# A transformer block with adaptive layer norm on eight cores: where the norm, the modulation and the values are computed

### What is the reference?

```python
mod = (silu(c) @ wmod).reshape(1, 6, 1, 1024)        # c: 1x1024, wmod: 1024 x 6144
sa, ca, ga, sb, cb, gb = (mod[:, i] for i in range(6))
ga, gb = (sign(g) * maximum(abs(g), 0.25) for g in (ga, gb))
h = layernorm(x) * (1 + ca) + sa                     # x: 2048 tokens x 1024
q, k, v = h @ Wq, h @ Wk, h @ Wv                     # 32 query heads, 8 key/value heads of 32
x = x + ga * (causal_softmax(rope(q) rope(k)^T / sqrt(32)) v) @ Wo
h = layernorm(x) * (1 + cb) + sb
y1 = h @ Wg + h @ g_lora_a @ g_lora_b                # Wg, Wu, Wd: 4-bit codes with one scale in 64
y2 = h @ Wu + h @ u_lora_a @ u_lora_b
x3 = relu(y1) * y2                                   # 2752 wide
x = x + gb * (x3 @ Wd + x3 @ d_lora_a @ d_lora_b)
```

### What does the change do?

- Keys and values are computed from raw tokens that the host hands over turned (features on partitions). The factor (1 + ca) and the mean's part go into the weights (`wkc`), the inverse deviation is multiplied in afterwards (a row spread by a matmul for keys, a column for values), and the part of sa is added as a bias, to keys before the rotation and to values at the end of attention.
- The queries alone still use a modulated `h`, made from block 0; half of them are computed after the blocks.
- The modulation is summed by one multiply-and-accumulate of VectorE for each tile (tiles with features on partitions); 8 tiles stand ahead of block 0, 18 fall in the blocks, 22 in the groups of attention. GpSimd computes nothing of it and issues its loads.
- The values stay on chip, with one column of ones for each head in place of 32.
- Output projection, second norm, feed-forward output and result have features on partitions. The norm's sums are matmuls; it starts when the projection of all 256 tokens is finished.

The diff, cut to its core:

```diff
-COLUMN_MODS = (SA, CA, SB, CB)
-MOD_TILES = [m * KD + t for m in (SA, CA, SB, CB, GA, GB) for t in range(KD)]
-EARLY_MODS = 2 * KD
-COLUMN_TILES = 4 * KD
-LATE_MODS = len(MOD_TILES) - EARLY_MODS
-MODS_PER_BLOCK = LATE_MODS // NBLK
...
+MOD_ORDER = (CA, SA, GA, SB, CB, GB)
+MOD_TILES = [m * KD + t for m in MOD_ORDER for t in range(KD)]
+FIRST_MODS = KD
+MOD_RING = 4
+MODS_OF_BLOCK = (0, 0, 0, 2, 2, 2, 2, 2)
+MODS_OF_GROUP = (3, 3, 3, 3, 3, 3, 2, 2)
+assert 2 * KD + sum(MODS_OF_BLOCK) + sum(MODS_OF_GROUP) == len(MOD_TILES)
...
+                def load_xt(b):
+                    if b >= 2:
+                        sp.wait_ge(v_done, b - 1)
+                    if b == 2:
+                        sp.wait_ge(mean_bc_used, 1)
+                    sp.dma_start(xt[b % 2][:], xt_d[b]).then_inc(xt_in[b % 2], DMA)
 
                 def load_trig(b):
...
+                for pair in range(KD // 2):
+                    sp.wait_ge(y_ready, pair + 1)
+                    sp.dma_start(out_d.rearrange("(j p) t -> p j t", p=P)[:, 2 * pair:2 * pair + 2, :], x1[:, 2 * pair:2 * pair + 2, :]).then_inc(y_out, DMA)
...
+                def load_mods(tiles):
+
+                    for i in tiles:
+                        if i >= FIRST_MODS + MOD_RING:
+                            pool.wait_ge(mod_summed, i - MOD_RING + 1)
+                        slot = (i - FIRST_MODS) % MOD_RING
+                        pool.dma_start(wm[slot][:], wmod_d[MOD_TILES[i]]).then_inc(wm_in[slot], DMA)
+
...
                 def copy_v(b):
 
                     act.wait_ge(v_done, b + 1)
-                    if b >= 2:
-                        act.wait_ge(v_out[b % 2], DMA * v_stores_before(b))
-                    last = act.activation(v_st[b % 2][:, 0, :], v_ps[:, 0:DKV], ACT.Copy)
+                    act.wait_ge(r_ready, b + 1)
+                    heads = [v_ps[b % 2][:, t * DKV:(t + 1) * DKV].rearrange("p (g d) -> p g d", d=HD) for t in range(2)]
+                    act.activation(v_fix[:, b, :, 0:HD], heads[0], ACT.Copy, scale=r_c[:, b, 0:1])
                     if b == 0:
-                        last = act.activation(v_st[b % 2][:, 1, :], v_ps[:, DKV:2 * DKV], ACT.Copy)
+                        last = act.activation(v_fix[:, NFIX - 1, :, 0:HD], heads[1], ACT.Copy, scale=r_c[:, b, 1:2])
                     else:
                         for m in range(2):
-                            last = act.activation(v_st[b % 2][:, 1 + m, :], v_ps[:, DKV:2 * DKV], ACT.Identity, scale=vmask[:, m, b - 1:b])
+                            last = act.activation(v_var[:, b - 1, :, m * HIGH_V:m * HIGH_V + HD], heads[1], ACT.Copy, scale=r_mask[:, b, m:m + 1])
                     last.then_inc(v_copied, 1)
...
-                def modulate_own(t):
-
-                    act.wait_ge(n2_turned, t + 1)
-                    for k in range(KD):
-                        last = act.activation(h2[:, k, t * P:(t + 1) * P], wide_ps[t][:, k, :], ACT.Identity,
-                                              scale=mod_c[:, 3, k:k + 1], bias=mod_c[:, 2, k:k + 1])
-                    last.then_inc(h2_ready, 1)
-
                 lines(ahead(units_before_x1, 0))
-                root(NBLK, slice(0, 1))
+                act.activation(work[:, 3, :], vmask[:, 0, 0:2], ACT.Sqrt)
+                for j in range(KD):
+                    act.wait_ge(centred, j + 1)
+                    act.activation(squares[:, j, :], h2[:, j, :], ACT.Square).then_inc(squared, 1)
+                root(NBLK)
+                for j in range(KD):
+                    act.wait_ge(n2_ready, j + 1)
+                    act.activation(h2[:, j, :], h2[:, j, :], ACT.Identity, scale=mod_c[:, CB, j:j + 1], bias=mod_c[:, SB, j:j + 1]).then_inc(h2_ready, 1)
                 lines(ahead(units_before_x1, 1))
-                modulate_own(0)
-                root(NBLK + 1, slice(1, 2))
-                modulate_own(1)
                 units = ahead(units_of_step, 0)
...
-                def sum_early(i):
-
-                    w = wm[i % WM_RING]
-                    dve.wait_ge(wm_in[i % WM_RING], DMA * (i // WM_RING + 1))
-                    chain.link(dve.tensor_tensor(w[:], w[:], silu_c[:].unsqueeze(2).to_broadcast([P, KD, P]), ALU.mult))
-                    for n in (KD // 2, KD // 4):
-                        chain.link(dve.tensor_tensor(w[:, 0:n, :], w[:, 0:n, :], w[:, n:2 * n, :], ALU.add))
-                    dve.tensor_tensor(w[:, 0, :], w[:, 0, :], w[:, 1, :], ALU.add).then_inc(mod_presummed, 1)
-
...
+                def sum_mods(tiles):
+
+                    for i in tiles:
+                        m, j = divmod(MOD_TILES[i], KD)
+                        if i < FIRST_MODS:
+                            w = first_wm[i]
+                            dve.wait_ge(first_wm_in[i], DMA)
+                        else:
+                            late = i - FIRST_MODS
+                            w = wm[late % MOD_RING]
+                            dve.wait_ge(wm_in[late % MOD_RING], DMA * (late // MOD_RING + 1))
+                        STT(w[:], w[:], 1.0, c_row[:], ALU.mult, ALU.mult, accum_out=mod_c[:, m, j:j + 1]).then_inc(mod_summed, 1)
+
+                def measure(b):
...
+                        dve.wait_ge(r_bc_copied, i + 1)
+                        ins = dve.tensor_tensor(raw[n % 2][:], kq_ps[n % 2].rearrange("p (c t) -> p c t", c=KC), two(r_bc[i % 2]), ALU.mult)
+                        ins.then_inc(kq_free[n % 2], 1)
+                        dve.wait_ge(kq_free[n % 2], n // 2 + 1)
+                        chain.link(dve.stream_shuffle(flat(by_sin), flat(raw[n % 2]), HALVES_SWAPPED))
+                        for part in range(KC):
+                            last = STT(by_cos[:, part, :], raw[n % 2][:, part, :], w_k[:, part:part + 1], c[:], ALU.add, ALU.mult)
+                            last = STT(by_sin[:, part, :], by_sin[:, part, :], w_swap[:, part:part + 1], s[:], ALU.add, ALU.mult)
+                        last.then_inc(raw_ready, 1)
+                        dve.wait_ge(raw_ready, i + 1)
...
+                chain.link(dve.tensor_scalar(mod_c[:, CA, :], mod_c[:, CA, :], 1.0, None, ALU.add))
+                dve.tensor_scalar(mean_w[:], mod_c[:, CA, :], 1.0 / D, None, ALU.mult).then_inc(ca_ready, 1)
+                dve.wait_ge(u_done, 1)
+                for k in range(KD):
+                    STT(wkc[:, k, :], wkv[:, k, :], mod_c[:, CA, k:k + 1], u_ps, ALU.mult, ALU.subtract).then_inc(wkc_ready, 1)
...
+                dve.tensor_tensor(h[:], xt[0][:], mean_bc_ps.unsqueeze(1).to_broadcast([P, KD, OWN]), ALU.subtract).then_inc(mean_bc_used, 1)
...
+                dve.tensor_tensor(h[:], h[:], r_bc[0][:].unsqueeze(1).to_broadcast([P, KD, OWN]), ALU.mult).then_inc(mean_bc_used, 1)
...
                     if g + 1 < NKV:
                         copy_max(g + 1)
-                    else:
...
-                    chain.link(moments(dve, chain, x1[t][:], stats[:, t, :, :], mv[:, t, :]))
-                    dve.tensor_scalar(work[:, 0, one], mv[:, t, 1:2], EPS, None, ALU.add).then_inc(var_ready, 1)
-                    dve.wait_ge(sqrt_done, NBLK + t + 1)
-                    inverse_root(dve, chain, work[:, :, one])
-                    dve.tensor_scalar(y_t[t][:], x1[t][:], mv[:, t, 0:1], work[:, 2, one], ALU.subtract, ALU.mult).then_inc(n2_ready, 1)
+                decoded(range(units_before_x1[0], units_before_x1[1]))
+                dve.wait_ge(xres_in, DMA)
+                for j in range(KD):
+                    dve.wait_ge(o_done, j // 2 + 1)
+                    STT(x1[:, j, :], wo_ps[j], mod_c[:, GA, j:j + 1], x1[:, j, :], ALU.mult, ALU.add).then_inc(x1_ready, 1)
+                dve.wait_ge(mean_done, 1)
+                for j in range(KD):
+                    dve.tensor_tensor(h2[:, j, :], x1[:, j, :], mean_ps, ALU.subtract).then_inc(centred, 1)
+                dve.wait_ge(var_done, 1)
+                dve.tensor_scalar(work[:, 0, :], var_ps, EPS, None, ALU.add).then_inc(var_ready, 1)
+                dve.wait_ge(sqrt_done, NBLK + 1)
+                inverse_root(dve, chain, work, r_c[:, NBLK, :]).then_inc(r2_ready, 1)
+                dve.wait_ge(r2_done, 1)
+                for j in range(KD):
+                    dve.tensor_tensor(h2[:, j, :], h2[:, j, :], r2_ps, ALU.mult).then_inc(n2_ready, 1)
+                decoded(range(units_before_x1[1], units_before_x1[2]))
 
                 for i, f in enumerate(FEED):
...
+                    dve.wait_ge(y_done, pair + 1)
+                    for j in (2 * pair, 2 * pair + 1):
+                        last = STT(x1[:, j, :], y_ps[j], mod_c[:, GB, j:j + 1], x1[:, j, :], ALU.mult, ALU.add)
+                    last.then_inc(y_ready, 1)
...
-                def turn(b, k):
-
-                    if k == 0:
-                        pe.wait_ge(xn_ready, 2 * (b + 1))
-                    if b or k >= 2:
-                        pe.wait_ge(h_ready, b * KD + k - 1)
-                    for t in range(2):
```

(161 more changed lines are left out.)

789 lines of the change are left out of this document (306 added, 483 removed).

### What did one profiled run look like?

The page is one execution under the profiler, slowest core; times in us unless marked ns, Lnnn a source line. Parts: engine busy times, 40 slices in busy tenths (PEclk is TensorE's granted clock), DMA queues, the critical chain, the costliest instruction groups (busy, mean ns, idle before and its releaser), DMA issues.

```text
span 966.9 us, 8813 instructions; the slowest of 8 cores (939.5 to 966.9 us)
## 1 busy us (share of the span) xinstructions
PE 820.9 (85%) x3024; PEld 505.1 (52%) x3024; DVE 527.1 (55%) x770; ACT 595.0 (62%) x759; POOL 118.2 (12%) x103
## 2 busy tenths in 40 slices
PE   5571979887875699889899799977999999998997
PEld 3361868766754344335344253334666666565652
DVE  5421868888974338266474468364454544555412
ACT  1026417556823266375474557849999999999910
POOL 0000546666660000000000000000000000000000
PEclk9765999999995699799897899987999999999998
DMA  8987379999759963746637325347575766675301
GB/s 267 319 237 174 111 207 297 271 263 274 204 135 233 196 182 104 166 143 154 165 116 176 94 65 177 118 120 217 149 207 161 211 193 182 191 200 154 121 1 43
DMA packets 114525, 169.19 MB, mean 175 GB/s; under 512 B 56400, under 2 KB 79840, under 8 KB 113584
## 3 DMA queue, kind: packets, MB, share of 16 engines
q1 hardware_dynamic: 106576, 140.24, 54.5%
q10 hardware_dynamic: 7808, 28.35, 8.8%
q0 software_dynamic: 96, 0.04, 0.0%
HBM read 143.78 MB, written 24.77 MB: 174 GB/s over the span
## 4 chain that ended last, share of the span: by engine, by line
PE 37%; ACT 24%; DMA 14%; DVE 12%; issue 6%; SPq 4%; POOL 1%; ACTq 0%; DVEq 0%
ACT dec_sb L619 23%; PE ps L1296 9%; DMA wm_sb<-wmod_d 4%; DMA qs_sb<-mrow_sb 4%; PE ps L1363 4%; DMA xn_sb<-x_d 3%; PE ps L1274 3%; PE ps L1158 3%; PE ps L1324 3%; PE ps L1379 3%; PE ps L1247 2%; PE ps L1277 2%; PE ps L1186 2%; DMA cod_sb<-ucodes_d 2%; DVE ctx_t_sb L1046 1%
## 5 line engine op out<-in xcount | busy, mean ns | idle before, releaser
L619 ACT ACTIVATE dec_sb<-dec_sb,cuts_sb 128x1024 f32<-128x1024 f32 (+1 forms) x330 | 372.7, 1136 | 6.7
L1363 PE MATMUL ps<-h_sb,gu_ring_sb 128*128 128x256 f32 (+1 forms) x704 | 163.3, 385 | 2.9 <-ACT z_sb L809 2.9
L782 ACT ACTIVATE pt_sb<-ps 128x512 f32<-128x512 f32 x136 | 81.1, 597 | 134.6 <-PE ps L1274 55.8
L1363 PEld LDWEIGHTS ps<-h_sb,gu_ring_sb 128*128 128x128 f32 (+1 forms) x704 | 131.1, 189 | 38.7 <-issue 17.1
L590 POOL TENSOR_TENSOR wm_sb<-wm_sb 128x512 f32<-128x512 f32 x64 | 94.6, 1478 | 162.1 <-DVE wm_sb L870 157.3
L1296 PE MATMUL ps<-pt_sb,v_fix_sb 128*64 128x512 f32 x160 | 95.8, 686 | 0.0
L619 ACT ACTIVATE dec_sb<-cod_sb,cuts_sb 128x1024 f32<-128x1024 int32 (+1 forms) x66 | 74.2, 1127 | 29.7 <-DMA cod_sb<-ucodes_d 17.0
L835 DVE TENSOR_SCALAR cod_sb<-cod_sb 128x1024 f32<-128x1024 int32 (+1 forms) x66 | 46.0, 697 | 80.9 <-ACT dec_sb L619 80.6
L998 DVE TENSOR_REDUCE cand_sb<-ps 128x1 f32<-128x1024 f32 x32 | 39.1, 1221 | 93.4 <-PE ps L1241 93.2
L1379 PE MATMUL ps<-d_ring_sb,x_sb 128*128 128x512 f32 (+1 forms) x176 | 84.4, 623 | 0.0
L838 DVE SCALAR_TENSOR_TENSOR dec_sb<-cod_sb,dec_sb 128x1024 f32<-128x1024 f32 (+1 forms) x66 | 83.0, 1258 | 1.8
(11 more groups left out here) (132 smaller groups left out, 1005.2 us busy)
## 6 DMA issues: line engine op xcount, KB each, us to landing
wm_sb<-wmod_d ACTq DMA_DIRECT2D x42, 512.0 KB, 7.7
stash<-dec_sb SPq DMA_DIRECT2D x24, 512.0 KB, 3.0
scl_sb<-dscale_d SPq DMA_DIRECT2D x44, 256.0 KB, 5.7
cod_sb<-gcodes_d SPq DMA_DIRECT2D x21, 512.0 KB, 5.5
scl_sb<-gscale_d SPq DMA_DIRECT2D x42, 256.0 KB, 6.0
cod_sb<-ucodes_d SPq DMA_DIRECT2D x21, 512.0 KB, 4.5
scl_sb<-uscale_d SPq DMA_DIRECT2D x42, 256.0 KB, 5.7
cod_sb<-dcodes_d SPq DMA_DIRECT2D x21, 512.0 KB, 5.1
```

The lines of the kernel that those rows point to most:

```text
L619: ins = act.activation(dec[b][0:rows, 0:cols], source[0:rows, 0:cols], ACT.Prelu, scale=scale, bias=cuts[0:rows, i:i + 1], alpha=alpha)
L782: act.activation(pt[at % PT_RING][:], st_ps[at % 2], ACT.Exp, scale=SCALE).then_inc(p_ready, 1)
L1363: last = pe.matmul(out, w[:, k * n:(k + 1) * n], h2[:, k, :], start=(k == 0), stop=False)
```

### How fast was the old version?

| | before |
|---|---|
| median of 3 runs | 974.94 us (972.86 to 979.82) |
| profiled execution | span 966.9 us, slowest core 3 (all cores 939.5 to 966.9 us) |
| TensorE busy | 820.9 us (85%) |
| ScalarE busy | 595.0 us (62%), 446.9 of it in the decode passes of line 619 |
| VectorE busy | 527.1 us (55%) |
| GpSimd busy | 118.2 us (12%) |
| moved by DMA | 169.19 MB, mean 175 GB/s |

### What happened to the run time?

Faster: a run takes 3.8% less time than it did.

The changed kernel takes 932.37 us (median of 4 runs, 925.76 to 937.56) against 977.38 us (4 runs, 972.86 to 980.38) for the kernel before, timed in turns: a ratio of 0.9622 (95% interval 0.9568 to 0.9676), which is 37 us less, between 32 and 42. In some executions one half of the chip shows a lower granted clock and the time is longer; the ratios leave these out, while the medians, which stand 45 us apart here, take in all executions.

What follows compares the result with a forecast made beforehand. The prediction took DMA to bound the kernel up to attention and ScalarE's decoding to bound the feed-forward part. Its terms summed as 975 - 60 + 5 + 13 - 1 = 932 us, between 905 and 965.

Steps and rivals of the forecast that it cites:

- Attention begins 60 us earlier: Before attention: fewer modulation tiles, no scratch traffic for values and later query stores were to start attention about 60 us earlier.
- The tally: Bytes loaded and stored up to attention, counted from tile sizes: about 66 MB left, some 243 us at 272 GB/s.
- The kernel is bounded by DMA up to attention: Before attention: DMA was called the bound, 87%, 96% and 87% busy in three of the four first windows.
- no limit: Before attention: TensorE loses the transposes and the modulation's matmuls, so it was not expected to bound the kernel.
- VectorE's work per block stays about as it is: Token blocks before attention: VectorE's work per block was expected to stay about unchanged.
- Keys begin near 35 us rather than 93: Block 0: with 8 tiles and 2 MB of weights ahead, its keys should begin near 35 us, not 93.
- +5 us in attention, from the 22 tiles: Attention: 22 modulation tiles move in, delaying scores and competing with the keys' return, for 5 us more.
- +13 us at the second norm: After the projection: norm about 16 us instead of 9, and ScalarE enters decoding one 7 us unit later, 13 us more.
- -1 us at the tail: End of the kernel: the output loses a pass, for 1 us less.

### Why was the prediction nearly right in size, and where its steps failed?

The forecast was 932 us, 43 us less, by four terms: 60 won before attention, 5 lost in it, 13 lost at the second norm, 1 won at the end. Measured were 37 us less by the ratio, and by stage, on the mean of the cores of one profiled execution each, 51 won up to attention, 9 lost in it and 9 lost from the output projection on. The main cause of the outcome is where the modulation's tiles are loaded and summed: with its 22 late tiles alone moved back from attention into the token blocks, attention began 33 us later (269.3 us against 235.9) and the kernel took 0.9898 of the time before in place of 0.9622; and the old kernel, with 13 MB of that load and the work on it cut, began attention 31 us earlier (256.1 against 287.2).

- **"Attention begins 60 us earlier": the mis-sized term, 51.3 on the mean of the cores and 47.9 on the slowest.** The tally gave 66 MB and 243 us to attention; the changed kernel moved 64.5 MB and began it at 242.7. But I set this against 307 us and 71 MB, the edge of a window, while the first scores of the old kernel stood at 290.6 us, at 66.7 MB. Of the bytes only some 2 MB went; what went with them were pauses of DMA, whose share from 97 us to the first scores of core 3 rose from 0.77 to 0.96.
- **"The kernel is bounded by DMA up to attention": half true.** It was not so in the old kernel, where DMA's share from 97 us to the first scores was 0.77. In the changed kernel with the 22 tiles back in the blocks DMA is at 1.01 and gives 317 GB/s, and the delay (9.5 MB, 30.6 us on core 3) is its work. With seven eighths of the turned tokens of blocks 2 to 7 not loaded (5.25 MB less), though, attention began only 2.7 us earlier, because TensorE then was busy all the time at a granted clock of 0.81. I had called TensorE "no limit" because its transposes and modulation matmuls fall away. They do, but with the transposes put back as dead work attention began only 1.5 us later, at a clock of 0.91 to 1.00; and only less data and transposes together moved it, by 10 us. "VectorE's work per block stays about as it is" missed too: ahead of attention VectorE was busy 192 us on core 3 of the old kernel and 154 us in the new one, and GpSimd 118 and 21 us.
- **"Keys begin near 35 us rather than 93": right for the new kernel** (33.8 us on core 3). In the old one the first key matmuls of block 0 started at 61 us, but the rest was held until 93. The chain of waits of the kernel before says by what:

```profile
62.98 1.93 SPq L412
65.64 14.51 DMA cod_sb<-ucodes_d
80.17 11.53 ACT dec_sb L619 x11
92.90 3.41 PE ps L1171 x8
```

  ScalarE first waited for a unit of codes, then decoded, and only then modulated the next block, whose transposes stand between the key matmuls of block 0. With keys from raw tokens nothing of ScalarE stands between TensorE and a block's keys. This may be part of the 20 us that the modulation's placement leaves unexplained; it was not tried by itself.

- **"+5 us in attention, from the 22 tiles": right in sign, wrong in cause.** VectorE was busy 184 us in the groups of attention with the tiles in it and 158 without (core 0), and attention took 321.2 and 321.0 us. No cost of theirs is seen there, unless a clock of 0.91 without them against 0.92 with them hides a few us. The 8.6 us go with the granted clock. These are windows of the groups of attention in the kernel before, core 0 and then core 3, the same instructions:

```profile
327.00:596.00 269.00, 245.09 (x797) 114.34 (x796) 159.19 (x236) 168.53 (x224) 0.00 (x0) 0.97 0.56 149
```

```profile
328.00:616.00 288.00, 259.15 (x801) 118.77 (x800) 160.72 (x237) 170.09 (x226) 0.00 (x0) 0.92 0.53 140
```

  At 0.97 they take 269 us, at 0.92 they take 288. The cores of the old kernel are at 0.92 to 0.97, those of the changed one at 0.91 to 0.94. That the clock makes the difference between these two cores is what the rows suggest; no run sets it. Why it is lower in the changed kernel stays open. The changed code of attention is not all of it: the old kernel, with only the modulation's load ahead of attention cut, took 317.6 us for its unchanged attention on cores 0 to 3, against 314.3 without the cut and 320.0 in the changed kernel.

- **"+13 us at the second norm": its pieces were nearly right, its effect was not.** The norm grew from 11.3 to 16.5 us. The forecast had 9 to 16; its 9 us end where the last modulation starts, not where it ends. And the low-rank product `z` is copied 63.1 us after the start of the projection where it was copied 51.3 us after it (core 6). But the stage from the projection to the end grew by 5.7 us only on six cores: the first gate product now stands ahead of the wait for `z`, and with the decoding of one unit by ScalarE moved to before the norm only 1.8 us were won. ScalarE's late entry was not the bound that I took it for. On cores 2 and 3 the stage grew by 17.5 us, with 50 us near its end (from 862 and 876 us on) at a granted clock of 0.81, where the others had 1.00; core 3 sets the profiled time. This goes with the execution and not with the code: in four variants of the changed kernel with the same code from the projection on, all 32 cores took 356.3 to 358.4 us for the stage, as the six did. So the loss that comes with the change is about 6 us there and not 9; why two cores ran at 0.81 is not shown.
- **"-1 us at the tail": right in sign, 2 us in size.** From the end of the last matmuls to the end of core 3 5.6 us became 3.5.

The gain before attention was put 9 us too large and the loss in attention 4 us too small; the losses behind it were put too large, at 12 us in all for 6 (9 with the two cores at 0.81), which took part of this back. That 932 us meets the measured median of 932.37 to within half a us is luck.

### What carries over to other kernels?

Work that only has to be done at some time, like loading and reducing a modulation, belongs into the stage that has slack on its engines and in DMA: here it cost 33 us in one stage and nothing that could be seen in the next. When a byte count is turned into a gain, set it against the instruction that ends the stage, not against the edge of a window. And when one cost is taken from a stage whose two limits lie close together, test the second with the first removed: two edits that show next to nothing alone (2.7 us less and 1.5 us more here) can show 10 us together.

### What did the runs show of the hardware?

```profile
97.00:145.00 48.00, 48.00 (x185) 40.70 (x184) 36.85 (x84) 17.23 (x22) 1.26 (x3) 0.81 1.00 312
```

```profile
97.00:145.00 48.00, 48.00 (x228) 42.37 (x227) 40.91 (x91) 17.80 (x24) 3.29 (x6) 1.00 0.99 307
```

  The first is core 1, the second core 2; both are busy throughout, and core 2 has 228 matmuls to 185. So a stream without gaps does not always get the lower level: in another execution with the same code up to attention (that with one unit decoded early) all eight cores were granted 0.79 to 0.81 in this window.

- The same decode pass of VectorE takes a mean of 1709 ns in the blocks of the kernel before, while GpSimd sums modulation tiles, and 1225 ns in those of the kernel after, where GpSimd only issues loads; these are the groups of VectorE from 93 to 281 us and from 97 to 232 us:

```profile
L838 DVE SCALAR_TENSOR_TENSOR dec_sb<-cod_sb,dec_sb 128x1024 f32<-128x1024 f32 x7 | 12.0, 1709 | 0.2
```

```profile
L762 DVE SCALAR_TENSOR_TENSOR dec_sb<-cod_sb,dec_sb 128x1024 f32<-128x1024 f32 x6 | 7.4, 1225 | 0.2
```

  In the feed-forward part of the kernel before, with GpSimd idle, it takes 1225 ns as well. The page "SBUF — State Buffer" of the Trainium skill (section "Who interferes with whom") has VectorE and GpSimd contend for one port pair, and the difference of 484 ns agrees with that. The prediction had not counted it.
